# A one-hot MLP on eight cores: the first-layer weights in seven loads instead of nine, with longer rows

## The chip, the cores and the metric

The kernel runs on the 8 NeuronCores of one Trainium2 chip. Each core takes 512 of the 4096 samples and has its own copy of all weights; the cores exchange nothing. The metric is the device time of the slowest core, in microseconds. A trace holds one profiled execution, and its times are counted from the first instruction of the core they belong to.

## What is computed

`z` holds 48 integers in 0..47 for each of 4096 samples. Each integer becomes a one-hot vector of 48, so a sample is a vector of 2304 zeros and ones. A small residual network follows, with batch norm folded into a scale and a shift:

```python
oh = jax.nn.one_hot(z, C).reshape(B, N * C)            # 4096 x 2304
x = relu(bn(oh @ w1.T + b1))                            # 512 wide
x = relu(bn(x @ w2.T + b2))                             # 256 wide
for i in range(2):
    r = x
    h = relu(bn(x @ rw1[i].T + rb1[i]))
    h = bn(h @ rw2[i].T + rb2[i])
    x = relu(h + r)
return (x @ wout.T + bout).reshape(-1)
```

## The kernel before

The first layer ("fc1") is the large one. Its 2304 inputs are cut into 18 **chunks** of 128; chunks 0 to 5 belong to the first 16 columns of `z` (group 0), 6 to 11 to the next 16, 12 to 17 to the last. For each chunk k four engines work in a row:

- SyncE ("SP") issues all loads at the start of the program, one after the other on one queue, without waiting: `z_rows` (16 rows of indices), then the loads of `w1`, between them two loads `z_wide` (the indices of group 1 and of group 2, each row broadcast to 8 partitions), then the batch-norm vectors, the small weights and `dense_w`.
- ScalarE (ACT) waits for the load that holds chunk k and copies the chunk to `w1_hi` in a rounded format; for chunks 0 to 2 in two halves of 256 columns (L360), else in one piece (L364).
- VectorE (DVE) makes the one-hot rows of the chunk (`make_onehot`, L427; group 0 from PSUM, groups 1 and 2 from `z_wide`) and then the remainder `w1_lo = w1_raw - w1_hi` (`split_lo`, L435).
- TensorE (PE) multiplies: 4 blocks of 128 features, each once with `w1_hi` and once with `w1_lo`, 8 matmuls of 512 columns a chunk (L223). For chunks 0 to 2 it goes by halves: two blocks hi, two blocks lo, and again.

Each engine goes through its chunks in order. Ahead of chunk 0, TensorE runs five warm-up matmuls (L296), two matmuls that spread the indices over the partitions (L299, L302), and then `fill(5)`: five matmuls of 256 columns on constants (L228) whose sums nobody reads. They stand where TensorE would have nothing to do until the first weights are there.

`W1_LOADS` says how many chunks come in each load. The weights lie in memory load by load, so that each of the 128 partitions gets one contiguous row of 2 KB per chunk in the load: a load of one chunk has rows of 2 KB, one of three has rows of 6 KB. A load has one semaphore, which releases its consumers when the whole load has landed:

```python
act.wait_ge(w1_in[LOAD_OF_CHUNK[k]], 16)
```

`Z_WIDE_BEHIND` says behind which loads of `w1` (counted from 0) the two `z_wide` loads are issued. Behind fc1 come the dense layers (L271, L283, L290), whose weights have landed long before.

Of the kernel before, what the change touches and what calls it, by code (L numbers as in the profile page):

```python
# [31 lines left out]


HALVES = [slice(0, HD1 // 2), slice(HD1 // 2, HD1)]
W1_LOADS = [1, 1, 1, 1, 2, 3, 3, 3, 3]
W1_FIRST = [sum(W1_LOADS[:i]) for i in range(len(W1_LOADS))]
LOAD_OF_CHUNK = [i for i, n in enumerate(W1_LOADS) for _ in range(n)]


Z_WIDE_BEHIND = [4, 6]  # L40


HALVED = 3
# [7 lines left out]
FILL = TB // 2  # L51
assert sum(W1_LOADS) == CHUNKS and M1 == 2 * M2 and P == NG * CG

# [26 lines left out]
def mlp_kernel(nc, z_t, w1_t, dense_t, bn_vectors, wout_t, bout, y):  # L80
    with ExitStack() as ctx:
# [6 lines left out]
        def sem(name):  # L88
            return ctx.enter_context(nc.semaphore(name))
# [42 lines left out]
        z_wide_in = [sem(f"z_wide_in{g}") for g in range(1, GROUPS)]  # L132
        w1_in = [sem(f"w1_in{i}") for i in range(len(W1_LOADS))]
        vectors_in = sem("vectors_in")
# [45 lines left out]
        def _(sp):  # L180
            def load_w1(i):
                chunks = slice(W1_FIRST[i], W1_FIRST[i] + W1_LOADS[i])
                rows = slice(W1_FIRST[i] * P, (W1_FIRST[i] + W1_LOADS[i]) * P)
                sp.dma_start(w1_raw[:, chunks, :],  # L184
                             w1_t[rows, :].rearrange("(p c) h -> p c h", c=W1_LOADS[i])
                             ).then_inc(w1_in[i], 16)

            def load_z_wide(g):
                sp.dma_start(z_wide[:, g - 1, :], z_t[g * NG:(g + 1) * NG, :].partition_broadcast(CG)
                             ).then_inc(z_wide_in[g - 1], 16)  # L190

            sp.dma_start(z_rows[:, :], z_t[:NG, :]).then_inc(z_in, 16)  # L192
            for i in range(len(W1_LOADS)):
                load_w1(i)
                if i in Z_WIDE_BEHIND:
                    load_z_wide(1 + Z_WIDE_BEHIND.index(i))
            sp.dma_start(vectors[:, :, :], bn_vectors).then_inc(vectors_in, 16)
# [22 lines left out]
        def _(pe):  # L220
# [5 lines left out]
            def fill(count):  # L226
                for _ in range(count):
                    nc.tensor.matmul(fc1_ps[M1 - 1][:, :FILL], one_w, one_rows[:, :FILL],  # L228
                                     start=True, stop=True)
# [65 lines left out]
            for _ in range(WARM_UP):  # L295
# [5 lines left out]
            pe.wait_ge(z_exact_ready, 2)  # L301
            nc.tensor.matmul(z_ps[:, :], pick[:, :, :].rearrange("n c g -> n (c g)"),  # L302
                             z_exact[:, :], start=True, stop=True).then_inc(z_spread, 1)
            fill(5)
            for k in range(HALVED):
                fc1_halved_chunk(k)
            for k in range(HALVED, TAIL_START):
# [40 lines left out]
        def _(act):  # L348
# [25 lines left out]
            for n, (cols, even, _) in enumerate(parts):  # L374
                for m in range(M2):

                    act.wait_ge(fc2_summed, M2 * n + m + 1)
                    norm_relu(x[0][:, m, cols], even[m][:, cols],
                              BN_FC2 + m).then_inc(x_ready[0], 1)
            for i in range(BLOCKS):  # L380
                for n, (cols, _, odd) in enumerate(parts):
                    for m in range(M2):

                        act.wait_ge(first_summed[i], M2 * n + m + 1)
                        norm_relu(hid[i][:, m, cols], odd[m][:, cols],
                                  bn_res(i, 0) + m).then_inc(hid_ready[i], 1)
                for n, cols in enumerate([part[0] for part in
                                          (parts if i < BLOCKS - 1 else tail_parts)]):
                    for m in range(M2):
                        if i == BLOCKS - 1 and n == len(tail_parts) - 1 and m == M2 - 1:  # L390
                            continue

                        act.wait_ge(presum_ready[i], M2 * n + m + 1)
                        col = bn_res(i, 1) + m
                        nc.scalar.activation(x[i + 1][:, m, cols], presum[i][:, m, cols], ACT.Relu,  # L395
                                             bias=bn_shift[:, col:col + 1]
                                             ).then_inc(x_ready[i + 1], 1)
# [163 lines left out]
```

## Time and profile before

| | us |
|---|---|
| median of 3 runs (lowest, highest) | 64.97 (64.93, 65.05) |
| the profiled execution | 64.61 |
| its span on the slowest core (core 2) | 62.8 |
| spans of the 8 cores | 61.7 to 62.8 |
| TensorE busy on core 2 | 59.9 |

The profiled execution lasts 1.8 us longer than the span of its slowest core, and 0.36 us less than the median. The span is what the views show. In them PE is TensorE's matmuls, PEld its weight loads, DVE VectorE, ACT ScalarE, SPq the queue of SyncE. A row of the timeline gives the start of a group of instructions, its duration, engine, line and operation, and in brackets how long the engine had been idle before it and what ended that.

### The profile page before, as it was taken

To read this page: it belongs to the slowest core of one execution; us is meant where nothing else is said; L and a number is where in the kernel's file an instruction comes from. 1 tells how busy PE (TensorE), PEld (TensorE's weight loads), DVE (VectorE), ACT (ScalarE), POOL (GpSimd) and SP (SyncE) were. 2 spreads that over 40 slices of the span, in tenths; PEclk is the share of its full clock that TensorE was granted. 3 is DMA by queue.
4 is the path that set the end of the run, shared out by engine and by line. 5 is a ranking of instruction groups with operands and counts; after the bars stand their busy time and mean duration, and the time that the engine had idled before them with its cause. 6 is when DMAs were issued, how large, how long until landed. Compare 5 with 4: busy or idle time off the path is not lost.

```text
span 62.8 us, 769 instructions; the slowest of 8 cores (61.7 to 62.8 us)
## 1 busy us (share of the span) xinstructions
PE 59.9 (95%) x276; PEld 48.0 (76%) x276; DVE 28.3 (45%) x68; ACT 26.1 (42%) x51; POOL 1.0 (2%) x7
## 2 busy tenths in 40 slices
PE   5999989999999999999999999999999999999970
PEld 1348857878888888888888888888888888889940
DVE  3459719579999899977000000000000055003880
ACT  5435044257580686010000456223056644852970
POOL 6000000000000000000000000000000000000000
PEclk9999999999999999999999999999999999999999
DMA  0399899999999995200000000000000000000000
GB/s 0 138 232 137 256 344 240 284 387 331 258 254 373 412 369 250 123 0 10 0 0 0 0 0 0 0 0 0 0 0 10 0 0 0 0 0 0 0 0 1
DMA packets 2041, 6.93 MB, mean 110 GB/s; under 512 B 484, under 2 KB 486, under 8 KB 1910
## 3 DMA queue, kind: packets, MB, share of 16 engines
q1 hardware_dynamic: 2036, 6.89, 36.0%
q8 instruction: 2, 0.03, 0.2%
q14 instruction: 1, 0.01, 0.0%
q10 hardware_dynamic: 2, 0.00, 0.0%
HBM read 6.89 MB, written 0.00 MB: 110 GB/s over the span
## 4 chain that ended last, share of the span: by engine, by line
PE 82%; DMA 10%; SPq 2%; ACT 1%; issue 1%; DVE 1%
PE fc_ps L223 47%; PE fc_ps L271 14%; PE even_ps L271 11%; DMA w_raw<-w_t 10%; PE odd_ps L271 5%; PE odd_ps L283 1%; PE fc_ps L283 1%; PE fc_ps L290 1%; SPq L184 1%; ACT w_hi L360 1%; SPq L192 1%; DVE y_row L512 1%; PE even_ps L290 1%
## 5 line engine op out<-in xcount | busy, mean ns | idle before, releaser
L223 PE MATMUL fc_ps<-onehot,w_hi 128*128 128x512 f32 x72 | 22.1, 402 | 0.2 <-ACT w_hi L360 0.2
L223 PE MATMUL fc_ps<-onehot,w_lo 128*128 128x512 f32 x72 | 21.4, 392 | 0.0
L223 PEld LDWEIGHTS fc_ps<-onehot,w_hi 128*128 128x128 f32 x72 | 13.5, 191 | 3.9 <-issue 0.8
L223 PEld LDWEIGHTS fc_ps<-onehot,w_lo 128*128 128x128 f32 x72 | 13.6, 190 | 3.2 <-DVE w_lo L435 0.2
L435 DVE TENSOR_TENSOR w_lo<-w_raw,w_hi 128x512 fp32r<-128x512 f32 (+1 forms) x21 | 12.6, 611 | 3.5 <-ACT w_hi L360 2.2
L498 DVE SCALAR_TENSOR_TENSOR presum<-even_ps,bn_scale,x 128x256 f32<-128x256 f32 x4 | 1.8, 484 | 25.2 <-PE even_ps L271 25.2
L364 ACT ACTIVATE w_hi<-w_raw 128x512 fp32r<-128x512 f32 x15 | 8.5, 623 | 6.6 <-DMA w_raw<-w_t 6.6
L350 ACT ACTIVATE h<-fc_ps,bn_shift,bn_scale 128x512 f32<-128x512 f32 x4 | 3.1, 780 | 8.9 <-PE fc_ps L223 8.9
L427 DVE TENSOR_SCALAR onehot<-z_wide,cats 128x512 fp32r<-128x512 int32 x12 | 5.8, 482 | 0.0
L395 ACT ACTIVATE x<-presum,bn_shift 128x256 f32<-128x256 f32 (+1 forms) x9 | 3.9, 471 | 3.3 <-DVE presum L498 3.2
L360 ACT ACTIVATE w_hi<-w_raw 128x256 fp32r<-128x256 f32 x6 | 2.1, 408 | 5.1 <-DMA w_raw<-w_t 5.1
L271 PE MATMUL odd_ps<-x,dense_w 128*128 128x256 f32 x16 | 3.8, 379 | 0.0
L271 PE MATMUL fc_ps<-x,dense_w 128*128 128x256 f32 x16 | 3.8, 379 | 0.0
L271 PE MATMUL even_ps<-hid,dense_w 128*128 128x256 f32 x16 | 3.8, 379 | 0.0
L427 DVE TENSOR_SCALAR onehot<-even_ps,cats 128x512 fp32r<-128x512 f32 x5 | 3.7, 745 | 0.0
L271 PE MATMUL fc_ps<-h,dense_w 128*128 128x256 f32 x16 | 3.6, 379 | 0.0
L271 PE MATMUL even_ps<-h,dense_w 128*128 128x256 f32 x16 | 3.6, 379 | 0.0
L271 PEld LDWEIGHTS even_ps<-h,dense_w 128*128 128x128 f32 x16 | 3.0, 190 | 0.4
L271 PEld LDWEIGHTS odd_ps<-x,dense_w 128*128 128x128 f32 x16 | 3.0, 190 | 0.4
L271 PEld LDWEIGHTS fc_ps<-h,dense_w 128*128 128x128 f32 x16 | 3.0, 190 | 0.4
L271 PEld LDWEIGHTS fc_ps<-x,dense_w 128*128 128x128 f32 x16 | 3.0, 190 | 0.4
L271 PEld LDWEIGHTS even_ps<-hid,dense_w 128*128 128x128 f32 x16 | 3.0, 190 | 0.4
(54 smaller groups left out, 33.7 us busy)
## 6 DMA issues: line engine op xcount, KB each, us to landing
w_raw<-w_t SPq DMA_DIRECT2D x4, 768.0 KB, 13.4
dense_w<-dense_t SPq DMA_DIRECT2D x1, 1536.0 KB, 18.6
w_raw<-w_t SPq DMA_DIRECT2D x4, 256.0 KB, 4.9
w_raw<-w_t SPq DMA_DIRECT2D x1, 512.0 KB, 9.2
z_wide<-z_t SPq DMA_DIRECT2D x2, 256.0 KB
vectors<-bn_vectors SPq DMA_DIRECT2D x1, 35.0 KB, 15.7
z_rows<-z_t SPq DMA_DIRECT2D x1, 32.0 KB, 1.7
wout<-wout_t SPq DMA_DIRECT2D x1, 1.0 KB, 15.3
```

Source lines behind the costliest of these rows:

```text
L184: sp.dma_start(w1_raw[:, chunks, :], w1_t[rows, :].rearrange("(p c) h -> p c h", c=W1_LOADS[i])).then_inc(w1_in[i], 16)
L223: return nc.tensor.matmul(fc1_ps[m][:, :], w[:, k, cols], onehot[:, k % SLOTS, :], start=first, stop=last)
L271: last = nc.tensor.matmul(out_ps[m][:, cols], dense_w[:, w_chunk + k, m * P:(m + 1) * P], src[:, k, cols], start=(k == 0), stop=(k == k_ch ...
L283: last = nc.tensor.matmul(out_ps[m][:, cols], dense_w[:, w_chunk + k, m * P:(m + 1) * P], src[:, k, cols], start=(k == 0), stop=(k == k_ch ...
L290: return nc.tensor.matmul(y_out[q], wout[:, m:m + 1], x[BLOCKS][:, m, quarters[q]], start=(m == 0), stop=(m == M2 - 1))
L350: return nc.scalar.activation(out, sums, ACT.Relu, bias=bn_shift[:, col:col + 1], scale=bn_scale[:, col:col + 1])
L360: nc.scalar.activation(w1_hi[:, k, cols], w1_raw[:, k, cols], ACT.Copy).then_inc(w1_hi_ready, 1)
L364: nc.scalar.activation(w1_hi[:, k, :], w1_raw[:, k, :], ACT.Copy).then_inc(w1_hi_ready, 1)
L395: nc.scalar.activation(x[i + 1][:, m, cols], presum[i][:, m, cols], ACT.Relu, bias=bn_shift[:, col:col + 1]).then_inc(x_ready[i + 1], 1)
L427: nc.vector.tensor_scalar(onehot[:, k % SLOTS, :], indices, cats[:, cg:cg + 1], None, ALU.is_equal).then_inc(onehot_ready, 1)
L435: nc.vector.tensor_tensor(w1_lo[:, k, cols], w1_raw[:, k, cols], w1_hi[:, k, cols].bitcast(F32), ALU.subtract).then_inc(w1_lo_ready, 1)
L498: nc.vector.scalar_tensor_tensor(presum[i][:, m, cols], sums[m][:, cols], bn_scale[:, col:col + 1], x[i][:, m, cols], ALU.mult, ALU.add).t ...
```

## The change

The first loads are merged: chunk 1 now shares a load with chunk 2, chunk 3 with chunk 4, chunks 5 to 7 and 8 to 10 and 11 to 13 come in threes, and the last load has four chunks. The `z_wide` loads go behind the fourth and the fifth load, that is behind chunks 7 and 10 where they were behind chunks 5 and 11. One filler is left out. The host lays out the weights by the same table.

```diff
-W1_LOADS = [1, 1, 1, 1, 2, 3, 3, 3, 3]
+W1_LOADS = [1, 2, 2, 3, 3, 3, 4]
 W1_FIRST = [sum(W1_LOADS[:i]) for i in range(len(W1_LOADS))]
 LOAD_OF_CHUNK = [i for i, n in enumerate(W1_LOADS) for _ in range(n)]
...
-Z_WIDE_BEHIND = [4, 6]
+Z_WIDE_BEHIND = [3, 4]
...
-            fill(5)
+            fill(4)
```

On SyncE the queue from the first load to the last of `w1` is this before; `128x512` is a load of one chunk, `128x1024` one of two.

```order
L192 DMA z_rows<-z_t 16x512
L184 DMA w_raw<-w_t 128x512 x4
L184 DMA w_raw<-w_t 128x1024
L189 DMA z_wide<-z_t 128x1x512
L184 DMA w_raw<-w_t 128x1536 x2
L189 DMA z_wide<-z_t 128x1x512
L184 DMA w_raw<-w_t 128x1536 x2
```

And this after the change:

```order
L192 DMA z_rows<-z_t 16x512
L184 DMA w_raw<-w_t 128x512
L184 DMA w_raw<-w_t 128x1024 x2
L184 DMA w_raw<-w_t 128x1536
L189 DMA z_wide<-z_t 128x1x512
L184 DMA w_raw<-w_t 128x1536
L189 DMA z_wide<-z_t 128x1x512
L184 DMA w_raw<-w_t 128x1536
L184 DMA w_raw<-w_t 128x2048
```

The load that holds chunk 1 is now twice as long (512 KB where it was 256 KB), and the first `z_wide` stands behind 8 chunks instead of 6. The orders of ScalarE and VectorE do not change. On TensorE only the number of fillers moves, between the matmul that spreads the indices and chunk 0.

```order
 L302 MATMUL even_ps<-z_exact,pick 128x512
-L228 MATMUL fc_ps<-const-bfloat16-1.0 128x256 x5
+L228 MATMUL fc_ps<-const-bfloat16-1.0 128x256 x4
 L223 MATMUL fc_ps<-onehot,w_hi 128x512 x2
 L223 MATMUL fc_ps<-onehot,w_lo 128x512 x2
```

The fillers stand where they stood, and one of them is gone.

## Rows read from the trace of the kernel before

**Rows 1.** Page of the slowest core: busy time; then GB/s in 40 slices of 1.57 us.
```profile
PE 59.9 (95%) x276; PEld 48.0 (76%) x276; DVE 28.3 (45%) x68; ACT 26.1 (42%) x51; POOL 1.0 (2%) x7
...
GB/s 0 138 232 137 256 344 240 284 387 331 258 254 373 412 369 250 123 0 10 0 0 0 0 0 0 0 0 0 0 0 10 0 0 0 0 0 0 0 0 1
```

**Rows 2.** Chain that ended last, core 2, in order of time: start, duration, what.
```profile
2.10 6.59 DMA w_raw<-w_t
...
8.71 0.43 ACT w_hi L360
...
9.28 29.62 PE fc_ps L223 x128
```

**Rows 3.** Timeline of TensorE, core 2, from the fillers to chunk 4.
```profile
3.51 1.27 PE L228 MATMUL fc_ps<-const-bfloat16-1.0 128*128 128x256 bf16 x5
4.72 1.17 PE L223 MATMUL fc_ps<-onehot,w_hi 128*128 128x512 f32 x2
...
7.12 0.62 PE L223 MATMUL fc_ps<-onehot,w_hi 128*128 128x512 f32 x2
...
9.28 0.70 PE L223 MATMUL fc_ps<-onehot,w_hi 128*128 128x512 f32 x2 [0.16 <-ACT w_hi L360]
...
11.20 1.08 PE L223 MATMUL fc_ps<-onehot,w_hi 128*128 128x512 f32 x4
...
13.04 1.14 PE L223 MATMUL fc_ps<-onehot,w_hi 128*128 128x512 f32 x4
```

**Rows 4.** Timeline of ScalarE, core 2: chunks 0 and 1, then chunk 2.
```profile
4.16 1.37 ACT L360 ACTIVATE w_hi<-w_raw 128x256 fp32r<-128x256 f32 x4 [1.93 <-DMA w_raw<-w_t]
8.71 0.72 ACT L360 ACTIVATE w_hi<-w_raw 128x256 fp32r<-128x256 f32 x2 [3.19 <-DMA w_raw<-w_t]
```

**Rows 5.** Timeline of ScalarE, core 1: chunk 1, then chunk 2.
```profile
4.84 0.73 ACT L360 ACTIVATE w_hi<-w_raw 128x256 fp32r<-128x256 f32 x2 [0.15 <-DMA w_raw<-w_t]
7.12 0.73 ACT L360 ACTIVATE w_hi<-w_raw 128x256 fp32r<-128x256 f32 x2 [1.55 <-DMA w_raw<-w_t]
```

**Rows 6.** Stages of 1 us on core 1; last columns: granted clock, DMA share, GB/s.
```profile
3.00:4.00 1.00, 1.00 (x6) 0.55 (x6) 0.58 (x3) 0.03 (x1) 0.00 (x0) 1.00 0.93 320
4.00:5.00 1.00, 1.00 (x6) 0.64 (x5) 0.81 (x3) 0.85 (x3) 0.00 (x0) 1.00 1.01 100
5.00:6.00 1.00, 1.00 (x6) 0.86 (x5) 1.00 (x3) 0.57 (x2) 0.00 (x0) 1.00 0.35 137
6.00:7.00 1.00, 1.00 (x6) 0.81 (x5) 1.00 (x3) 0.00 (x0) 0.00 (x0) 1.00 1.07 381
```

**Rows 7.** Timeline of TensorE, core 1: the start of chunk 1.
```profile
6.48 0.62 PE L223 MATMUL fc_ps<-onehot,w_hi 128*128 128x512 f32 x2
```

**Rows 8.** Timeline of ScalarE, core 5: chunk 2.
```profile
7.75 0.73 ACT L360 ACTIVATE w_hi<-w_raw 128x256 fp32r<-128x256 f32 x2 [2.06 <-DMA w_raw<-w_t]
```

**Rows 9.** Timeline of TensorE, core 5: the start of chunk 1.
```profile
6.60 0.62 PE L223 MATMUL fc_ps<-onehot,w_hi 128*128 128x512 f32 x2
```

**Rows 10.** Span and mean granted clock of three cores.
```profile
core 0: 62.6 us, clock 1.000
...
core 2: 62.8 us, clock 1.000
...
core 5: 62.2 us, clock 1.000
```

**Rows 11.** Timeline of ScalarE, core 4: chunks 2, 3, and the load of chunks 4 and 5.
```profile
6.78 0.73 ACT L360 ACTIVATE w_hi<-w_raw 128x256 fp32r<-128x256 f32 x2 [1.06 <-DMA w_raw<-w_t]
7.79 0.63 ACT L364 ACTIVATE w_hi<-w_raw 128x512 fp32r<-128x512 f32 x1 [0.29 <-DMA w_raw<-w_t]
11.13 1.16 ACT L364 ACTIVATE w_hi<-w_raw 128x512 fp32r<-128x512 f32 x2 [2.71 <-DMA w_raw<-w_t]
```

**Rows 12.** Timeline of VectorE, core 5: first one-hot from z_wide (chunk 6), remainder of chunk 6.
```profile
13.52 0.49 DVE L427 TENSOR_SCALAR onehot<-z_wide,cats 128x512 fp32r<-128x512 int32 x1
15.95 0.69 DVE L435 TENSOR_TENSOR w_lo<-w_raw,w_hi 128x512 fp32r<-128x512 f32 x1 [1.94 <-ACT w_hi L364]
```

**Rows 13.** Timeline of TensorE, core 0: the first two matmuls of chunk 0, and the next.
```profile
4.54 1.20 PE L223 MATMUL fc_ps<-onehot,w_hi 128*128 128x512 f32 x2
5.54 1.05 PE L223 MATMUL fc_ps<-onehot,w_lo 128*128 128x512 f32 x2
```

**Rows 14.** Timeline of TensorE, core 7: the five fillers.
```profile
3.55 0.81 PE L228 MATMUL fc_ps<-const-bfloat16-1.0 128*128 128x256 bf16 x5
```

## The prediction

> **What bounds the kernel now.** I read the busy line first: TensorE is busy 59.9 of 62.8 us [rows 1], so time can only be won or lost where it waits or runs at half its pace. The chain of work that ended last shows where a wait still counts: it runs back from 29.62 us of unbroken fc1 matmuls, which begin at 9.28 us, through a copy by ScalarE to a load of `w1` that landed at 8.71 us [rows 2]. Up to there loads set the end; from there on TensorE alone does. The third view is TensorE's timeline: a chunk takes 1.84 us at full pace (11.20 to 13.04), chunk 0 starts at 4.72 us, chunk 1 at 7.12, chunk 2 at 9.28 [rows 3]. Chunk 2's start is the one the chain names: its load came late, and 0.57 us lie between landing and first matmul (9.28 less 8.71) [rows 2]. Chunk 1 waits for nothing: ScalarE copied it straight behind chunk 0, four half copies in one run from 4.16 us [rows 4]. So the question is when the load with chunk 1 will land, now that it is also the load with chunk 2.
>
> **The loads of chunks 1 to 4.** The bytes ahead of the end of the new second load are the same as ahead of the end of today's third: `z_rows` and chunks 0, 1 and 2. What today divides them is seen on core 1, whose ScalarE waits for both: chunk 1 has landed at 4.84 us, chunk 2 only at 7.12 [rows 5]. 2.3 us for 256 KB is slow, and the stages show why: 320 GB/s at 3 to 4 us, then 100 and 137, then 381 [rows 6]. Two microseconds of hardly any transfer fall just behind the landing of chunk 1. Today they delay a chunk that TensorE needs at about 8.3 us; after the change they delay the one it needs at 6.48.
>
> The landing of the new second load is bounded so. Early end: the hole is tied to the third load or to its address and does not fall into the longer load; then 256 KB more at 320 GB/s take 0.8 us behind 4.84, 5.6 us. Late end: it lands when chunk 2 lands today, 7.12 us on core 1, 7.75 on core 5, 8.71 on core 2 [rows 4, 5, 8]. The mean rate gives a value between: on core 1 the stages from 3 to 6 us bring some 557 KB [rows 6], some 0.2 MB came before (138 GB/s in a slice of 1.57 us) [rows 1], and `z_rows` and chunks 0 to 2 are 0.82 MB, so the last bytes come at about 6.2 us, with the landing somewhat behind and as late as the slowest of the transfer engines. I take the late end, because the nearest rows are of the very same bytes at the same place in the queue.
>
> The longer rows can take back little. In the slices in which loads with rows of 6 KB run unhindered the page has up to 412 GB/s, against 381 in the first stage behind the hole, still mostly rows of 2 KB [rows 1, 6]. 8% of 512 KB is 0.1 us.
>
> The cost by core, start of chunk 1 then (landing plus 0.57) less its start now:
> - core 1: 7.12 + 0.57 = 7.69 against 6.48 [rows 5, 7], 1.2 us;
> - core 5: 7.75 + 0.57 = 8.32 against 6.60 [rows 8, 9], 1.7 us;
> - core 2: 8.71 + 0.57 = 9.28 against 7.12 [rows 3, 4], 2.2 us, of which it loses 0.3 already today ahead of chunk 2: what starts at 9.28 would be chunk 1 and not chunk 2, one chunk of 1.84 us later.
>
> What is queued behind the waiting copy: on ScalarE the copies of all later chunks, on VectorE the remainder of chunk 1 and behind it the one-hot of chunk 2 (0.75 us). Both come with TensorE still busy on chunk 1 for 1.84 us, so I price the queue at nothing; without that cover it would cost up to 0.4 us.
>
> Chunk 2 is there with chunk 1 and can't wait any more. Chunk 3 now lands with chunk 4: today that moment is 11.13 us on core 4, the latest against its start, where chunk 3 alone comes at 7.79 [rows 11]. With chunk 1 at 6.78 + 0.57 = 7.35, chunk 3 is due at 7.35 + 3.7 = 11.0, and ready at 11.13 + 0.63 + 0.15 = 11.9: another 0.8 us on that core. On core 2 the same sum leaves nothing, since it is later by itself. Core 4 is not the last core even so.
>
> **The z_wide loads.** The first one now has 512 KB more ahead of it, 1.3 us at 381 GB/s and about 2.1 at 250. Today core 5 makes its first one-hot from it at 13.52 us, and then waits 1.94 us for the weights of chunk 6 [rows 12]. Those weights now come ahead of it, so that 1.94 us is cover for the shift; chunk 6 is also due later by the wait at chunk 1. Cost nothing; without the cover at most 0.2. The weights of chunk 6, which are late today on core 5, come earlier: up to 0.3 us back there.
>
> **One filler less.** Five take 1.27 us at half pace (core 2) and 0.81 at full (core 7) [rows 3, 14], one thus about 0.2 or 0.1. On core 2 chunk 0 starts when its weights are ready (4.16 + 0.41 for the first half copy + 0.15), so nothing is gained. On core 0 the first two matmuls take 1.00 us to the next against some 0.85 at half pace [rows 13], so up to 0.15 may be gained. The view's granted clock is 1.00 in every stage, yet the pace of 1.20 us for two matmuls against 0.62 later shows the lower level (1.2 GHz) on cores 0 and 2 at that point. A filler less leaves TensorE idle 0.1 to 0.2 us more before the pace has risen; no row shows what that does.
>
> **The sum.** Core 2 would end at 62.8 + 1.9 = 64.7, core 5 at 62.2 + 1.7 = 63.9 [rows 10]. The lag of 8.71 us on core 2 is one core of eight, and need not come each time; so I take the slowest core between the two, nearer the lower: 64.0, 1.2 us more. Against the profiled execution's own 64.61 that is 65.8; the median stands 0.36 above that execution, so I forecast 66.2.
>
> The Trainium skill ("DMA: Bandwidth & Descriptors", section on why a DMA increments its semaphore by 16) says that only the full count means that all data landed, since each engine posts its own share. By that rule a merged load hands over nothing until its slowest engine is done; the lag on core 2 (8.71 against 7.12 on core 1) is in line with it.
>
> **The rivals.**
> - *The hole doesn't reach the longer load: faster.* For it: it begins just behind the second load today, and may belong to the third. Against it: nothing in the stages says that it follows the load and not the time. It decides if the load lands on every core by about 5.9 us (chunk 1's start of 6.48 less 0.57). Then core 2 loses its 0.4 us ahead of chunk 2, core 0 with 62.6, or 62.45 with the filler's gain, is last: 64.97 less 0.2 to 0.35, 64.7. Some cores' chunk 1 may wait a little even so, which makes it no change. A sentence of the skill speaks for this one: the same page's "Rules for kernel authors" has many small transfers merged into large ones, as each costs a fixed time. By its formula for one transfer (about 2.0 us and the bytes at 436 GB/s), an estimate would have 512 KB there 3.2 us after issue, ahead of need; in this trace 6.59 us pass between issue and the landing of 256 KB [rows 2].
> - *The pace is lost too: much slower.* TensorE idles 1 us or more in front of chunk 1, beside one filler less; today's longest idle there is 0.3. If its pace stays at or falls back to half for one or two chunks more, each costs 1.84 us: 67.5 to 68.5.
> - *Chunk 6 waits for z_wide, alone:* if the loads come early but `z_wide` slips by 2.1 us, chunk 6 waits 0.3: 65.3.
>
> **Chances.** Forecast 0.62 (65.6 to 67.2, core 5 to core 2 with its error), first rival 0.26 (0.17 of it faster, 0.09 within 0.2%, which is about what a measurement of this kernel can tell), second 0.08, third 0.04. Slower is the sum of 0.62, 0.08 and 0.04. The range from 64.7 to 67.2 leaves out the second rival and the lower end of the first.
>
> **What would show it.** Right: in the profile after, ScalarE waits for the load of chunk 1 until 7 us or more on most cores, TensorE idles about 1 us ahead of chunk 1 and not again ahead of chunk 2, 3 (core 4 apart) or 6, and the stages at 4 to 6 us still bring no more than 100 to 140 GB/s. Wrong: chunk 1's copy starts by 6 us; or the hole moved; or the first matmuls of chunk 1 run at half pace.

## The result, and the profile after

| | before | after |
|---|---|---|
| median of 6 runs (lowest to highest), us | 65.01 (64.85 to 67.27) | 65.84 (65.65 to 66.26) |
| ratio to before, 95% interval | | 1.016 (1.0117 to 1.0202) |
| the profiled execution, us | 64.61 | 65.8 |
| spans of the 8 cores in it, us | 61.7 to 62.8 | 62.9 to 64.0 |

The kernel became slower by 1.6%, about 1.0 us; the forecast was 66.2, 1.2 us more than before. Ratios leave disturbed executions out, medians do not.

The page of the slowest core, now core 5, answers to [rows 1]: its busy time, and GB/s in 40 slices of 1.6 us.

```profile
PE 60.7 (95%) x275; PEld 48.9 (76%) x275; DVE 28.4 (44%) x68; ACT 26.0 (41%) x51; POOL 1.0 (2%) x7
...
GB/s 0 105 213 179 316 330 292 250 306 350 224 328 407 418 303 223 67 0 10 0 0 0 0 0 0 0 0 0 0 0 0 10 0 0 0 0 0 0 0 1
```

Most cores show what was forecast. On core 1, ScalarE's timeline (chunk 0; then chunks 1 and 2 in one run) and TensorE's (the end of chunk 0; the start of chunks 1, 2 and 3) answer to [rows 5, 7].

```profile
3.87 0.72 ACT L360 ACTIVATE w_hi<-w_raw 128x256 fp32r<-128x256 f32 x2 [1.65 <-DMA w_raw<-w_t]
7.01 1.34 ACT L360 ACTIVATE w_hi<-w_raw 128x256 fp32r<-128x256 f32 x4 [2.42 <-DMA w_raw<-w_t]
```

```profile
5.91 0.62 PE L223 MATMUL fc_ps<-onehot,w_lo 128*128 128x512 f32 x2
7.57 0.71 PE L223 MATMUL fc_ps<-onehot,w_hi 128*128 128x512 f32 x2 [1.05 <-ACT w_hi L360]
...
9.50 0.62 PE L223 MATMUL fc_ps<-onehot,w_hi 128*128 128x512 f32 x2
...
11.34 1.07 PE L223 MATMUL fc_ps<-onehot,w_hi 128*128 128x512 f32 x4
```

Chunk 1 was copied at 4.84 us before and is copied at 7.01 now; TensorE stood idle 1.05 us for it, and from then on it runs a chunk in 1.84 to 1.93 us without a wait. By the same row of their own timelines the eight cores start to copy chunk 1 at 6.98 to 7.81 us, and seven of them have TensorE idle ahead of it, 0.25 to 1.42 us. The stages of 1 us on core 1 answer to [rows 6]; the slow one is still there, and it now lies inside the load that chunk 1 waits for.

```profile
3.00:4.00 1.00, 1.00 (x6) 0.55 (x6) 0.57 (x3) 0.13 (x1) 0.00 (x0) 1.00 0.83 231
4.00:5.00 1.00, 1.00 (x6) 0.56 (x5) 0.93 (x3) 0.60 (x2) 0.00 (x0) 1.00 1.64 291
5.00:6.00 1.00, 1.00 (x6) 0.82 (x6) 0.81 (x2) 0.00 (x0) 0.00 (x0) 1.00 0.43 131
6.00:7.00 1.00, 0.53 (x3) 0.10 (x1) 0.00 (x0) 0.00 (x0) 0.00 (x0) 1.00 0.98 303
```

Bytes alone do not give the landing. By 6 us core 1 had moved 885 KB (653 in the first three of these stages, 232 ahead of them), more than the 819 KB of the index rows and chunks 0 to 2, and yet the load was handed over at 7.01 us: part of what had moved belonged to later loads, while the last bytes of this one were still to come.

The slowest core of this execution tells another story. Its chain (start, duration, what; compare [rows 2]) does not go through the load of chunk 1 at all, but through the first load and unbroken matmuls from 5.16 us. TensorE's timeline under it shows why.

```profile
1.18 3.39 DMA w_raw<-w_t
4.58 0.02 issue
4.60 0.42 ACT w_hi L360
5.02 0.14 issue
5.16 34.90 PE fc_ps L223 x144
```

```profile
5.16 1.19 PE L223 MATMUL fc_ps<-onehot,w_hi 128*128 128x512 f32 x2 [0.55 <-ACT w_hi L360]
6.15 1.05 PE L223 MATMUL fc_ps<-onehot,w_lo 128*128 128x512 f32 x2
7.00 1.05 PE L223 MATMUL fc_ps<-onehot,w_hi 128*128 128x512 f32 x2
7.85 1.05 PE L223 MATMUL fc_ps<-onehot,w_lo 128*128 128x512 f32 x2
8.71 0.68 PE L223 MATMUL fc_ps<-onehot,w_hi 128*128 128x512 f32 x2
```

Chunk 0 took 3.55 us instead of 1.84, since its matmuls ran at half pace (0.85 us for two) to the end, though the view's granted clock is 1.00 in these stages. The load of chunks 1 and 2 had landed by then:

```profile
7.81 1.34 ACT L360 ACTIVATE w_hi<-w_raw 128x256 fp32r<-128x256 f32 x4 [2.49 <-DMA w_raw<-w_t]
```

With 0.57 us behind the landing chunk 1 could have started at 8.38; the pace held it until 8.71. So one execution's slowest core leaves two causes: the later load, and a TensorE at half pace, with which the missing filler could have to do. The experiments separate them.

### The profile page after: what moved, and what is told of

It reads as the page before. It is cut to its first block, busy times and chain, and to the rows that moved or that the text cites. A ratio compares the mean times of both kernels' runs of the same rounds, so it can differ in the third digit from the quotient of the medians.

```text
span 64.0 us, 765 instructions; the slowest of 8 cores (62.9 to 64.0 us)
## 1 busy us (share of the span) xinstructions
PE 60.7 (95%) x275; PEld 48.9 (76%) x275; DVE 28.4 (44%) x68; ACT 26.0 (41%) x51; POOL 1.0 (2%) x7
## 4 chain that ended last, share of the span: by engine, by line
PE 89%; DMA 5%; ACT 1%; SPq 1%; DVE 1%; issue 0%
PE fc_ps L223 55%; PE fc_ps L271 13%; PE even_ps L271 11%; PE odd_ps L271 5%; DMA w_raw<-w_t 5%; PE odd_ps L283 1%; PE fc_ps L283 1%; PE fc_ps L290 1%; ACT w_hi L360 1%; SPq L192 1%; DVE y_row L512 1%; PE even_ps L290 1%
## 5 line engine op out<-in xcount | busy, mean ns | idle before, releaser
L223 PE MATMUL fc_ps<-onehot,w_lo 128*128 128x512 f32 x72 | 22.2, 404 | 0.0
L223 PEld LDWEIGHTS fc_ps<-onehot,w_hi 128*128 128x128 f32 x72 | 14.1, 197 | 4.1 <-DVE onehot L416 1.0
L223 PEld LDWEIGHTS fc_ps<-onehot,w_lo 128*128 128x128 f32 x72 | 14.1, 196 | 3.2
```

The costliest lines, as they stand in the source:

```text
L223: return nc.tensor.matmul(fc1_ps[m][:, :], w[:, k, cols], onehot[:, k % SLOTS, :], start=first, stop=last)
```

## The experiments

All nine kernels do the whole computation; times are beside runs of the kernel before on the same chip.

| kernel | median, us (lowest to highest, runs) | ratio to before, 95% interval |
|---|---|---|
| before, beside the first four | 64.99 (24 runs) | |
| 1: only chunks 1 and 2 merged | 65.85 (65.73 to 66.11, 6) | 1.0158 (1.0110 to 1.0205) |
| 2: the change, chunks 1 and 2 apart | 65.10 (64.58 to 66.31, 12) | 0.9998 (0.9953 to 1.0044) |
| 3: the change, five fillers | 65.96 (65.37 to 66.20, 6) | 1.0148 (1.0090 to 1.0207) |
| 4: before, four fillers | 64.96 (64.61 to 66.28, 13) | 0.9987 (0.9951 to 1.0023) |
| before, beside the next four | 64.78 (11 runs) | |
| 5: before, chunk 1 waits for two loads | 65.72 (65.54 to 65.98, 6) | 1.0140 (1.0100 to 1.0179) |
| 6: chunks 1 to 3 merged | 67.87 (66.29 to 69.88, 4) | none on record |
| 7: before, loads begin later | 66.63 (1) | none on record |
| 8: before, ScalarE issues the first load | 66.39 (65.88 to 66.97, 6) | 1.0227 (1.0168 to 1.0286) |
| before, beside the last | 64.74 (17 runs) | |
| 9: the same, a little later | 65.14 (64.70 to 66.52, 12) | 1.0064 (1.0021 to 1.0106) |

The theory: chunk 1 pays for being handed over with chunk 2. The rivals: the filler and TensorE's pace; or the later merges and the place of the `z_wide` loads.

**1. One part alone.**

```diff
-W1_LOADS = [1, 1, 1, 1, 2, 3, 3, 3, 3]
+W1_LOADS = [1, 2, 1, 2, 3, 3, 3, 3]
...
-Z_WIDE_BEHIND = [4, 6]
+Z_WIDE_BEHIND = [3, 5]
```

> The kernel before with one edit: chunks 1 and 2 share a load of 512 KB; five fillers, all other loads and the z_wide loads behind the same chunks as before. Theory (chunk 1 waits for a load twice as long, which lands at 7 to 8 us): ratio to the kernel before 1.010 to 1.018, ScalarE starts on chunk 1 at 7.0 to 7.8 us on every core, TensorE idles 0.5 to 1.5 us ahead of chunk 1. Rival (the cost is the missing filler and TensorE's pace): no change, 0.997 to 1.003. Rival (the cost is in the later merges or the place of the z_wide loads): no change.

Measured 1.0158: this one merge gives the whole cost of the change. The copy of chunk 1 starts at 6.75 to 8.18 us, a wider spread than expected, and TensorE idles 0.26 to 1.26 us ahead of chunk 1 on seven cores, and on core 6 too little to show. On core 3 of it (64.0 us) ScalarE's and TensorE's rows for chunk 1 are

```profile
8.11 1.34 ACT L360 ACTIVATE w_hi<-w_raw 128x256 fp32r<-128x256 f32 x4 [3.25 <-DMA w_raw<-w_t]
```

```profile
8.67 0.71 PE L223 MATMUL fc_ps<-onehot,w_hi 128*128 128x512 f32 x2 [0.91 <-ACT w_hi L360]
```

Here a core among the slowest does wait for the merged load, 0.56 us from its landing to the first matmul.

**2. That part undone.**

```diff
-W1_LOADS = [1, 2, 2, 3, 3, 3, 4]
+W1_LOADS = [1, 1, 1, 2, 3, 3, 3, 4]
...
-Z_WIDE_BEHIND = [3, 4]
+Z_WIDE_BEHIND = [4, 5]
```

> The changed kernel with one part undone: chunk 1 and chunk 2 have loads of their own again; four fillers, all other loads merged as in the change. Theory: chunk 1 lands at about 4.8 us, the cost is gone, ratio 0.997 to 1.004. Rival (filler and pace): the cost stays, 1.010 to 1.018. Rival (later merges, z_wide): the cost stays.

Measured 0.9998: nothing of the cost is left, with the later merges, the other place of `z_wide` and four fillers still in. Its interval allows them 0.4% at most. In single executions a later merge can still hold a core: the profiled one was long (66.04 us), and on core 6 of it, the slowest with 64.2, the load of chunks 3 and 4 landed at 11.84 us and TensorE stood idle 1.31 us ahead of chunk 3:

```profile
11.84 1.15 ACT L364 ACTIVATE w_hi<-w_raw 128x512 fp32r<-128x512 f32 x2 [4.34 <-DMA w_raw<-w_t]
```

Chunk 1 was copied as late as 6.53 us there (core 3), not at about 4.8 as expected, and TensorE lost some 0.2 us by it.

**3. The filler back, and 4. the filler taken from the kernel before.**

```diff
-            fill(4)
+            fill(5)
```

The fourth kernel is the opposite edit, made on the kernel before.

> The changed kernel with the fifth filler back. Theory: like the changed kernel, ratio 1.012 to 1.020 to the kernel before, since the load of chunk 1 still lands at 7 us or later. Rival (filler and pace): the slowest cores no longer run chunk 0 at half pace to 8.7 us, ratio at most 1.005.

> The kernel before with four fillers. Theory: 0.997 to 1.003. Rival (filler and pace): some cores keep half pace for a chunk longer, the slowest core is 0.8 to 1.5 us later, ratio 1.010 to 1.020.

Measured 1.0148 and 0.9987: the filler's removal costs and gains nothing that shows (0.9951 to 1.0023). In the third kernel core 2 (63.6 us) ran its fillers and chunk 0 at full pace and still waited for chunk 1:

```profile
3.48 0.72 PE L228 MATMUL fc_ps<-const-bfloat16-1.0 128*128 128x256 bf16 x5
4.62 0.70 PE L223 MATMUL fc_ps<-onehot,w_hi 128*128 128x512 f32 x2 [0.41 <-ACT w_hi L360]
...
8.33 0.71 PE L223 MATMUL fc_ps<-onehot,w_hi 128*128 128x512 f32 x2 [1.63 <-ACT w_hi L360]
```

The profiled execution of the fourth kernel was a long one (66.05 us), and not by its pace either: its slowest core, core 1 with 64.2 us, ran only the first half of chunk 0 at half pace and then waited 1.54 us for chunk 2, whose load, unmerged, landed at 10.18 us:

```profile
10.18 0.72 ACT L360 ACTIVATE w_hi<-w_raw 128x256 fp32r<-128x256 f32 x2 [4.03 <-DMA w_raw<-w_t]
```

**5. The wait without the transfer.** The merged load differs from two loads in its rows, its length and its one semaphore. This kernel has the loads of before and only adds a wait:

```diff
             for k in range(HALVED):
                 act.wait_ge(w1_in[LOAD_OF_CHUNK[k]], 16)
+                if k == 1:
+                    act.wait_ge(w1_in[LOAD_OF_CHUNK[2]], 16)
```

> The kernel before with all its loads, rows and five fillers; only ScalarE, ahead of its copy of chunk 1, also waits for the load of chunk 2. Nothing is left out. Theory (what costs is that chunk 1 is handed over with chunk 2, not the transfer itself): ratio to the kernel before 1.010 to 1.018, as with the merged load. Rival (the longer rows or the longer load are themselves slower or later): at most half of that, 1.000 to 1.007.

Measured 1.0140, within the interval of the change: what costs is the handing over. That the longer rows are themselves slower or faster does not show (1.0100 to 1.0179 here, 1.0110 to 1.0205 in kernel 1). On core 6, the slowest with 63.7 us, both waits are over at 7.82 us and TensorE stood idle 1.86 us:

```profile
7.82 1.34 ACT L362 ACTIVATE w_hi<-w_raw 128x256 fp32r<-128x256 f32 x4 [3.24 <-DMA w_raw<-w_t]
```

```profile
8.38 0.71 PE L223 MATMUL fc_ps<-onehot,w_hi 128*128 128x512 f32 x2 [1.86 <-ACT w_hi L362]
```

One semaphore for both chunks and one wait for both loads cost the same, 1.0158 and 1.0140. The Trainium skill ("DMA: Bandwidth & Descriptors", section on why a DMA increments its semaphore by 16) says that only the full count means that all data has landed; this pair of kernels is in line with it.

**6. Three chunks in the load.**

```diff
-W1_LOADS = [1, 1, 1, 1, 2, 3, 3, 3, 3]
+W1_LOADS = [1, 3, 2, 3, 3, 3, 3]
...
-Z_WIDE_BEHIND = [4, 6]
+Z_WIDE_BEHIND = [2, 4]
```

> Chunks 1, 2 and 3 share a load of 768 KB, chunks 4 and 5 as before, five fillers. Theory: chunk 1 now lands when chunk 3 lands in the kernel before (7.8 to 9.6 us by core), about 0.9 us later than with the pair: ratio 1.024 to 1.034. Rival (any merge costs a fixed wait, since the slow stage at 4 to 6 us is all there is): 1.012 to 1.020, as with the pair.

None of the four times, 66.29 to 69.88, lies in the expected range: they begin just under it, at 2.3% over before, and three go beyond it. In the profiled execution (69.88) the load landed at 7.7 to 10.7 us, and on the slower cores something is added. Core 5, with 68.0 us the second slowest, waits for it 3.83 us; these are TensorE's rows for chunk 1 there, then stages of 1 us (the last columns are granted clock, DMA share, GB/s):

```profile
11.11 0.71 PE L223 MATMUL fc_ps<-onehot,w_hi 128*128 128x512 f32 x2 [3.83 <-ACT w_hi L360]
11.65 0.68 PE L223 MATMUL fc_ps<-onehot,w_lo 128*128 128x512 f32 x2
12.13 1.05 PE L223 MATMUL fc_ps<-onehot,w_hi 128*128 128x512 f32 x2
```

```profile
9.00:10.00 1.00, 0.00 (x0) 0.00 (x0) 0.00 (x0) 0.00 (x0) 0.00 (x0) 1.00 0.90 281
...
12.00:13.00 1.00, 1.00 (x5) 0.75 (x4) 1.00 (x3) 0.68 (x2) 0.00 (x0) 0.55 1.00 367
13.00:14.00 1.00, 1.00 (x4) 0.81 (x3) 1.00 (x3) 0.88 (x2) 0.00 (x0) 0.50 1.04 299
14.00:15.00 1.00, 1.00 (x4) 0.80 (x3) 1.00 (x3) 0.00 (x0) 0.00 (x0) 0.50 0.95 375
```

The granted clock fell to 0.50, the lower level (1.2 GHz), a microsecond after the matmuls had begun again, and two matmuls took 0.85 us instead of 0.46 until 15.5 us. So on this core the longer wait cost twice. The clock fell in the same way on cores 1, 2 and 7, which had waited 2.10, 2.84 and 4.23 us for chunk 1; on core 3 it stayed at 1.00 after 2.39 us, so the length of the wait alone does not decide. This is what the second rival of the prediction describes.

**7. When is the slow stage?**

```diff
+            sp.wait_ge(z_in, 16)
             for i in range(len(W1_LOADS)):
                 load_w1(i)
```

> The kernel before, but SyncE waits until the index rows have landed (about 2.3 us) before it issues the first load of w1, so all w1 loads start some 1.3 us later. A look at the stages of 1 us. If the slow stage belongs to the loads (so long behind their start), the stages with 60 to 180 GB/s move from 4 to 6 us to about 5.3 to 7.3 us. If it belongs to the time in the program, they stay at 4 to 6 us and the first load itself lands late, at 6 us or more. The time is 1 to 1.5 us longer either way.

Stages of 1 us on core 5:

```profile
4.00:5.00 1.00, 0.81 (x4) 0.27 (x2) 0.30 (x1) 0.00 (x0) 0.00 (x0) 1.00 0.82 303
5.00:6.00 1.00, 0.03 (x1) 0.06 (x1) 0.07 (x1) 0.59 (x2) 0.00 (x0) 1.00 1.01 367
6.00:7.00 1.00, 1.00 (x3) 0.81 (x4) 1.00 (x3) 0.86 (x3) 0.00 (x0) 1.00 0.78 72
7.00:8.00 1.00, 1.00 (x4) 0.81 (x3) 1.00 (x4) 0.00 (x0) 0.00 (x0) 1.00 0.90 207
8.00:9.00 1.00, 1.00 (x4) 0.81 (x3) 1.00 (x4) 0.72 (x2) 0.00 (x0) 1.00 0.97 289
```

The slow stage moved with the loads, to 6 to 8 us here. On all eight cores the stage from 4 to 5 us now has 277 to 377 GB/s, where the kernel before had 41 to 188; the slow one lies between 5 and 8 us by core and is shallow on some (on core 2 no stage there is under 188). So it belongs to the stream of loads and not to the program's clock. What makes it is open. It does not sit at a load's border: with the merged load the bytes of chunk 2 meet it just the same. The time, 66.63, is 1.85 us over the kernel before, more than expected: on five cores chunk 0 ran at half pace nearly throughout (3.55 us on core 7, from 5.78 to 9.33), on the other three it took 1.92 to 1.94 us.

**8 and 9. Two tries at a faster kernel.** If the first load came earlier, everything behind it might; ScalarE can issue it beside SyncE.

```diff
             for i in range(len(W1_LOADS)):
-                load_w1(i)
+                if i > 0:
+                    load_w1(i)
...
+            act.dma_start(w1_raw[:, 0, :], w1_t[:P, :]).then_inc(w1_in[0], 16)
             nc.scalar.activation(table_probe[:, :], nc.const_aps.tensor(0.0, [1, 1], F32), ACT.Sqrt)
```

> The kernel before, but the load of chunk 0 is issued by ScalarE at its start, beside the load of the index rows on SyncE, so every later load is issued some 0.4 us earlier. A try at a faster version. If the start of fc1 hangs on the landing of chunk 0 and 2, ratio 0.993 to 0.998 (chunk 0 lands by 3.7 us on every core, chunk 2 by 7). If the transfers are slow for another reason than their issue, no change, 0.998 to 1.002.

It was 2.3% slower, outside both expected ranges. On core 0 the index rows came in time and its span was 61.9 us; on core 7, the slowest with 64.8, VectorE had to wait for them almost a microsecond longer (first row core 0, second core 7):

```profile
2.69 0.48 DVE L481 CAST z_exact<-z_rows 16x256 bf16<-16x256 int32 x2 [0.95 <-DMA z_rows<-z_t]
```

```profile
3.56 0.48 DVE L481 CAST z_exact<-z_rows 16x256 bf16<-16x256 int32 x2 [1.82 <-DMA z_rows<-z_t]
```

Five of the eight cores had them at 3.28 us or later. That is not the whole loss on core 7: chunk 0 began 1.14 us later than in the kernel before (5.51 against 4.37), and then its matmuls ran at half pace, 3.43 us for the chunk where it took 1.97:

```profile
5.51 1.20 PE L224 MATMUL fc_ps<-onehot,w_hi 128*128 128x512 f32 x2
...
8.94 0.63 PE L224 MATMUL fc_ps<-onehot,w_hi 128*128 128x512 f32 x2
```

The ninth kernel lets ScalarE wait for GpSimd's first result ahead of that issue (`act.wait_ge(cat_index_set, 1)`).

> The kernel before, but ScalarE issues the load of chunk 0 a little behind the index rows (it waits for GpSimd's first result at about 1.0 us; SyncE issues the index rows at 0.74). A second try at a faster version, after the first let the index rows land late on three cores. If the index rows now keep their lead everywhere, chunk 0 lands some 0.2 us earlier and the ratio to the kernel before is 0.995 to 1.000; if they still come late on some cores, 1.005 to 1.025.

1.0064: most of the loss is gone, and still no gain. The index rows were still late on some cores (2.50 to 3.25 us in the profiled execution, 2.49 to 2.87 in that of the kernel before), the second of the two cases expected. Neither kernel beats the one before.

## Why the prediction came out as it did

- *Chunk 1 is ready when chunk 2 was, and 0.57 us later TensorE starts.* It held: 7.01 us on core 1 where 7.12 was forecast, 7.81 on core 5 where 7.75; 0.56 us to the matmul. Kernels 1, 2 and 5 show that, within their intervals, this is the whole cost.
- *Core 2 at 9.28 us, span 64.7.* Too much: the lag of 8.71 us [rows 4] was that execution's; here the load landed at 7.58 on core 2 and its span was 63.4. The forecast leaned on it only in part (64.0 for the slowest, between 63.9 and 64.7).
- *Core 5 at 63.9 by its wait.* It ended at 64.0, but not by that step: TensorE had chunk 0 at half pace until 8.71 us and did not wait for chunk 1. The number met by luck, the step did not: 0.33 us of it are the pace (8.71 less 8.38), which the sum did not have. On other cores and in kernels 1, 3 and 5 the wait does decide.
- *From the profiled execution, 65.8, to the median, 66.2.* This term missed. 65.8 is what the profiled execution took, but the 0.36 us by which the median stood above it before did not come again: it is 65.84, 0.04 above.
- *Chunk 3 late on core 4 by 0.8 us.* It did not come. Its load landed at 10.28 us, not at 11.13 [rows 11], chunk 1 had begun at 8.20 us and not at 7.35, and chunk 3 started at 11.96 straight behind chunk 2. Core 6 of kernel 2 shows that such a wait can come in a single execution.
- *`z_wide` costs nothing.* Held: on core 5 the first one-hot from it ran at 14.19 us, and chunk 6, which needs it, started at 16.09 behind chunk 5 without a gap; the weights of chunk 6 were no longer late, as they were in [rows 12].
- *The filler is worth little.* Held in the medians of kernels 3 and 4.
- *The slow stage at 4 to 6 us, 100 to 140 GB/s.* Only in part: core 1 had 291 GB/s at 4 to 5 us and the slow stage, shorter now, at 5 to 6. A hole that moved is one of the prediction's own signs of being wrong. The load landed only 0.11 us earlier for it (7.01 against 7.12), about 0.8 behind the 6.2 that the mean rate gave; to take the late end was right.
- *First rival, chunk 1 there by 5.9 us:* on none of the eight cores (6.98 to 7.81 us). On core 4 of kernel 3 the pair did land at 5.84, so it can happen. The rule of the Trainium skill to merge many small transfers ("DMA: Bandwidth & Descriptors", "Rules for kernel authors") speaks for the change; measured, it lost 1.6%, since chunk 1 now waits for the bytes of chunk 2 (kernel 5). The estimate of 3.2 us from issue to landing rests on a formula that this page of the Trainium skill gives for transfers issued from GpSimd, and these are issued by SyncE; core 1 took 5.8 us (median of its two loads of 512 KB).
- *Second rival, the pace is lost behind the wait:* not in the changed kernel, whose chunk 1 took 1.89 to 1.94 us on every core; kernel 6 met it. Its 67.5 to 68.5 is the price of one chunk more at half pace; two would make it about 69.5 (65.8 and twice 1.84).

What remains open is why single cores run chunk 0 at half pace. It happened for half the chunk before the change too [rows 13], and one filler more or less did not change the medians. In kernel 7 TensorE idled 0.81 to 1.34 us ahead of chunk 0, and five cores kept half pace through it; three, with 0.81 to 1.09 us, did not, so the idle time may have to do with it but does not settle it.

## What to carry to other kernels

At the start of a pipeline, price a merged load by when its last byte lands and who needs its first one, not by its bandwidth: the cost is that landing plus the way to the matmul (0.56 us here), less the time at which the first chunk was due. An extra wait on an unchanged stream of loads is a cheap way to measure such a merge without its transfer. Where cores differ by chance, the slowest core of one execution is a sample; look at what holds several of them before giving the cause.

## What the hardware showed beside that

- Some 2 us behind the first bytes of the loads there is a stage of 1 to 2 us at 72 to 207 GB/s between stages at 289 and more, on the cores shown (core 1, and core 5 of kernel 7), and it moves when the loads move.
- Behind waits of 2.10 to 4.23 us in front of the matmuls the granted clock fell to 0.50 on four cores of kernel 6, and it stayed so for about 3 us; behind 2.39 us on core 3 there, and 1.05 and 1.42 us in the changed kernel, it did not. The Trainium skill ("TensorE: Matmul & The Clock Gate", section "HAM oscillation") tells of kernels whose TensorE falls back to the low clock while it waits for DMA; core 7 of kernel 6 agrees, but on cores 1, 2 and 5 the clock fell only about a microsecond after the matmuls had begun again.
- 32 KB of index rows landed at 2.69 to 3.60 us by core when a load of 256 KB was issued on another queue at the same moment (kernel 8), and at 2.49 to 2.87 in the kernel before, where that load was issued behind them on the same queue.
